# A selective scan: one product in three moved from TensorE and VectorE to GpSimd, and the steps around the scan placed anew

**Trace summary.** How to read it: one execution, slowest core, us unless ns; L and a number is a source line. 1 busy time by engine, 2 the same in 40 slices (tenths; PEclk the granted TensorE clock), 3 DMA queues, 4 the chain that set the end, 5 groups by cost and what they waited for, 6 DMA issues and landing times. The chain is left out here.

```text
span 9340.3 us, 119914 instructions
## 1 busy us (share of the span) xinstructions
PE 8565.4 (92%) x31456; PEld 3075.6 (33%) x31456; DVE 7836.0 (84%) x10019; ACT 5816.2 (62%) x9630; POOL 5548.0 (59%) x2593
## 2 busy tenths in 40 slices
PE   0999999999999999999999999999987979979998
PEld 0222222222222222222222222222223545545554
DVE  5588989888899988888889888888995757758888
ACT  0566666666666666666666666666654645546666
POOL 0467666766677666766677666766674533333333
PEclk9999999999999999999999999999978989999999
DMA  9344444444444444444444444444446875555553
GB/s 264 110 149 148 151 146 148 147 152 144 142 149 153 152 142 153 147 149 143 147 150 152 144 143 151 147 148 142 148 148 145 196 188 150 151 135 126 135 135 88
DMA packets 736741, 1391.47 MB, mean 149 GB/s; under 512 B 40929, under 2 KB 209121, under 8 KB 725698
## 3 DMA queue, kind: packets, MB, share of 16 engines
q1 hardware_dynamic: 715586, 1279.72, 45.4%
q10 hardware_dynamic: 18944, 82.78, 2.4%
q0 software_dynamic: 1792, 25.17, 0.7%
HBM read 1145.35 MB, written 242.16 MB: 149 GB/s over the span
## 5 line engine op out<-in xcount | busy, mean ns | idle before, releaser
L721 POOL TENSOR_TENSOR p<-h,c_t 128x1024 f32<-128x1024 f32 x1536 | 3745.5, 2443 | 2092.8 <-DVE h L681 2083.6
L681 DVE TENSOR_TENSOR_SCAN h<-da,hst,ps_x 128x512 f32<-128x512 f32 x3072 | 3753.7, 1264 | 193.4 <-ACT da L575 182.6
L575 ACT ACTIVATE da<-dtb,a_neg 128x512 f32<-128x512 f32 x3072 | 2045.0, 714 | 1046.3 <-DVE h L681 930.6
L674 DVE TENSOR_TENSOR ps_x<-ps_x,b_t 128x512 f32<-128x512 f32 x3072 | 1975.7, 689 | 422.8 <-PE ps_x L388 418.5
L388 PE MATMUL ps_x<-dtx,xsel 32*128 32x512 f32 x6144 | 1767.0, 652 | 146.9 <-DVE h L681 146.7
L388 PE MATMUL ps_pp<-xin,taps 96*128 96x512 f32 (+1 forms) x4608 | 1708.7, 609 | 39.7 <-DMA xin<-xn_chunks 39.7
L388 PEld LDWEIGHTS ps_pp<-xin,taps 96*128 96x128 f32 (+1 forms) x4608 | 559.4, 162 | 1153.5 <-issue 1067.2
L388 PEld LDWEIGHTS ps_x<-dtx,xsel 32*128 32x128 f32 x6144 | 465.9, 185 | 1399.9 <-DVE h L681 825.5
L388 PE MATMUL ps_pp<-xa,wm 128*128 128x512 f32 (+3 forms) x2048 | 748.2, 680 | 120.7 <-ACT xa L564 53.3
L388 PE MATMUL ps_y<-p,ysel 128*32 128x512 f32 x6144 | 834.7, 616 | 6.4 <-POOL p L721 6.4
L575 ACT ACT_TABLE_LOAD x441 | 565.8, 1283 | 26.1 <-DMA dtb<-dt_rows 14.2
(11 more groups left out here) (148 smaller groups left out, 11390.3 us busy)
## 6 DMA issues: line engine op xcount, KB each, us to landing
dtb<-dt_rows SPq DMA_DIRECT2D x3072, 256.0 KB
dt_rows<-dt SPq DMA_DIRECT2D x64, 768.0 KB, 3.8
b_xt<-in_x SPq DMA_DIRECT2D x32, 1536.0 KB, 12.8
b_dl<-delta_chunks SPq DMA_DIRECT2D x32, 1536.0 KB, 17.4
spectrum<-b_fa SPq DMA_DIRECT2D x128, 384.0 KB, 6.0
b_at<-spectrum SPq DMA_DIRECT2D x64, 768.0 KB, 8.9
spectrum_back<-b_dt ACTq DMA_DIRECT2D x32, 1536.0 KB, 5.1
b_dd<-spectrum_back SPq DMA_DIRECT2D x64, 768.0 KB, 13.9
```

The costliest lines, as they stand in the source:

```text
L575: ins = nc.scalar.activation(da[:, s % 2, j, :], dtb[:, s % NDT, j, :], ACT.Exp, scale=a_neg[:, 2 * s + j:2 * s + j + 1])
L674: nc.vector.tensor_tensor(bu[:, j, :], bu[:, j, :], b_t[:, par, b, :], ALU.mult)\
L681: ins = nc.vector.tensor_tensor_scan(h[:, s % NH, j, :], da[:, s % 2, j, :], bu[:, j, :], hst[:, 2 * s + j:2 * s + j + 1], ALU.mult, ALU.add)
L721: return nc.gpsimd.tensor_tensor(out, a, b, op)
```

**Old kernel.**

| | us |
|---|---|
| Time, median of 3 | 9333.42 (9322.9 to 9336.13) |
| The profiled execution: its own time | 9342.01 |
| The profiled execution: span | 9340.3 |
| TensorE busy (whole span) | 8565.4 (92%) |
| VectorE busy | 7836.0 (84%) |
| ScalarE busy | 5816.2 (62%) |
| GpSimd busy | 5548.0 (59%) |

**Reference program.**

```python
xm = silu(conv1d(xm) + c1_b)
dbl = einsum('bld,ed->ble', xm, xp_w)          # 12 columns for dt, 16 for B, 16 for C
dt = softplus(einsum('blr,dr->bld', dt_r, dt_w) + dt_b)
A = -exp(A_log)
def step(h, inp):
    dt_t, x_t, B_t, C_t = inp
    da = exp(dt_t[..., None] * A)
    h = da * h + (dt_t * x_t)[..., None] * B_t[:, None, :]
    return h, einsum('bdn,bn->bd', h, C_t)
y = ys + xm * Dp
y = y * silu(z)
```

**Change tried.** In every third unit (`by_pool`) the spread rows of dt*x come by DMA out of a new store in DRAM (`dx_rows`) into `dxb`, and GpSimd multiplies them by B there, two units ahead of their use. TensorE's and VectorE's products for that unit fall away, and ScalarE writes the unit's decay into the free `ps_x`, so that VectorE's scan reads the decay from PSUM and the product from SBUF. The projections to B, C and dt are laid out as blocks of rows and columns that stand side by side in the array; the copy of their result goes from VectorE to ScalarE, and the last addition of softplus from GpSimd to VectorE. The steps ahead of the scan are placed in other units, mostly one or two later, and ScalarE loads the table of the exponential right after the steps that use another.

```diff
+NDX = 2
+UD, UP = 16, 8
+def by_pool(s):
+    return s % 3 == 2
+def before(s):
+    return s - s // 3
...
# DMA (SyncE)
+                def load_dx(V, sv, pv):
+                    tile, m, slot = sv // 8, sv % 8, sv // 3 % NDX
+                    wait(sp, h_ready, V - 5)
+                    for j in range(2):
+                        row = 32 * (2 * (m % 2) + j) + 8 * (m // 2)
+                        sp.dma_start(dxb[:, slot, j, :],
+                                     dx_rows[pv, tile, row:row + 8, :].unsqueeze(1).to_broadcast([8, NS, TC]))\
+                            .then_inc(dx_in[slot], 16)
...
                         if S and s + AHEAD < UN:
                             load_dt(U + AHEAD, s + AHEAD, par)
+                            if by_pool(s + AHEAD):
+                                load_dx(U + AHEAD, s + AHEAD, par)
...
+                        if pre and s == 20:
+                            wait_step(sp, DX, i1, "x")
+                            sp.dma_start(dx_rows[1 - par].rearrange("t p c -> p t c"), dtx[:, 1 - par, :, :])\
+                              .then_inc(dx_stored, 16)
...
# TensorE
-                CONV_AT = [0, 0, 2, 5, 9, 12, 15, 18, 22, 26, 30, 33, 36]
+                CONV_AT = [0, 3, 6, 9, 12, 15, 18, 22, 26, 31, 36]
...
-                            wait(pe, h_ready, U - 1)
-                            for j in range(2):
-                                row = 32 * (2 * (m % 2) + j)
-                                ins = mm(ps_x[:, s % 2, j, :], xsel[row:row + 32, m // 2, :],
-                                         dtx[row:row + 32, par, tile, :], True, True)
-                            ins.then_inc(x_ready, 1)
+                            if not by_pool(s):
+                                wait(pe, h_ready, U - 1)
+                                for j in range(2):
+                                    row = 32 * (2 * (m % 2) + j)
+                                    ins = mm(ps_x[:, s % 2, j, :], xsel[row:row + 32, m // 2, :],
+                                             dtx[row:row + 32, par, tile, :], True, True)
+                                ins.then_inc(x_ready, 1)
...
-                            for n in T:
-                                ins = mm(bank_a[0:C, :], xpw[:, n, :], xs[:, nx, n, :], n == 0, n == 2)
-                            ins.then_inc(PE.sem, 1)
+                            mm(bank_a[0:64], xpw[:, 0, :], xs[:, nx, 0, :], True, False)
+                            mm(bank_a[64:128], xpw[:, 0, :], xs[:, nx, 1, :], True, False)
+                            mm(bank_a[0:64], xpw[0:64, 1, :], xs[0:64, nx, 2, :], False, True)
+                            mm(bank_a[64:128], xpw[64:128, 1, :], xs[64:128, nx, 2, :], False, True).then_inc(PE.sem, 1)
...
# ScalarE
-                ZG_AT = {10: (0, 1), 12: (2, 3, 4), 16: (5,)}
-                XA_AT = (16, 19)
+                ZG_AT = {11: (0, 1), 13: (2, 3, 4), 17: (5,)}
+                XA_AT = (17, 20)
...
-                                ins = nc.scalar.activation(da[:, s % 2, j, :], dtb[:, s % NDT, j, :], ACT.Exp,
+                                at = ps_x[:, s % 2, j, :] if by_pool(s) else da[:, s % 2, j, :]
+                                ins = nc.scalar.activation(at, dtb[:, s % NDT, j, :], ACT.Exp,
                                                            scale=a_neg[:, 2 * s + j:2 * s + j + 1])
...
+                            if s == 7:
+                                wait_step(act, PE, i1, "xp")
+                                wait_step(act, PE, i1 - 1, "dt2")
+                                wait(act, bc_stored, 32 * i1)
+                                nc.scalar.activation(xp[:, :], bank_a, ACT.Copy).then_inc(AC.sem, 1)
...
+                        if (pre and (s in (0, 5) or s in ZG_AT)) or (conv and s in XA_AT):
+                            nc.scalar.preload_act_table_set("natural_log_exp_and_others")
...
# VectorE
-                            for j in range(2):
+                            if by_pool(s):
+                                decay, bu = px, dxb[:, slot, :, :]
+                                wait(dve, u_pool, r * UP + (s // 3 + 1))
+                            else:
+                                decay, bu = da[:, s % 2, :, :], px
+                                wait(dve, x_ready, done + 1)
+                            for j in range(0 if by_pool(s) else 2):
                                 nc.vector.tensor_tensor(bu[:, j, :], bu[:, j, :], b_t[:, par, b, :], ALU.mult)\
                                   .then_inc(u_ready, 1)
...
-                                nc.vector.tensor_copy(xp[:, :], bank_a[0:C, :]).then_inc(DV.sem, 1)
...
+                            if s == 17:
+                                wait_step(dve, PO, i1, "l")
+                                nc.vector.tensor_tensor(dt_[:, :, :], dt_[:, :, :], lg[:, :, :], ALU.add)\
+                                  .then_inc(DV.sem, 1)
+                            if s == 18:
+                                wait_step(dve, DV, i1, "d")
                                 nc.vector.tensor_tensor(dtx[:, nx, :, :], dt_[:, :, :], xs[:, nx, :, :], ALU.mult)\
                                   .then_inc(DX.sem, 1)
...
# GpSimd
+                            if by_pool(s + 2):
+                                v = s + 2
+                                slot, b = v // 3 % NDX, v // 8 if v < 16 else v % 2
+                                wait(pool, dx_in[slot], (r * (UP // NDX) + v // 3 // NDX) * 32 + 32)
+                                tt(dxb[:, slot, :, :], dxb[:, slot, :, :],
+                                   b_t[:, par, b:b + 1, :].to_broadcast([128, 2, TC]), ALU.mult).then_inc(u_pool, 1)
+                            wait(pool, h_ready, U + 1)
...
-                            if s == 16:
-                                wait_step(pool, PO, i1, "l")
-                                tt(dt_[:, :, :], dt_[:, :, :], lg[:, :, :], ALU.add).then_inc(PO.sem, 1)
```

More of the change, by code:

```diff
@@ L194, in sem @@
             return ctx.enter_context(nc.semaphore(name))
-        win = sb("win", [C, 3, 128])
-        taps = sb("taps", [C, 9, 3, 128])
-        wgate = sb("wgate", [C, 3, 128])
+        win = sb("win", [C, DI])
+        taps = sb("taps", [C, 9, DI])
+        wgate = sb("wgate", [C, DI])
         wm = sb("wm", [128, 2, 6, 128])
@@ L202, in scan_stage @@
         wout = sb("wout", [128, 3, C])
-        xpw = sb("xpw", [128, 3, C])
-        dtw = sb("dtw", [C, 3, 128])
+        xpw = sb("xpw", [128, 2, 64])
+        dtw = sb("dtw", [128, 2, 128])
         cols = sb("cols", [128, 3, 6])
@@ L226, in scan_stage @@
         lg = sb("lg", [128, 3, TC])
-        xp = sb("xp", [C, TC])
+        xp = sb("xp", [128, TC])
         hst = sb("hst", [128, 3 * NS])
@@ L232, in scan_stage @@
         dtb = sb("dtb", [128, NDT, 2, TC])
+        dxb = sb("dxb", [128, NDX, 2, TC])
         p = sb("p", [128, NPR, 2, TC])
@@ L255, in _ @@
                     sp.dma_start(flat, w[name]).then_inc(s_w, 16)
-                for k in range(3):
-                    sp.dma_start(taps[:, :, k, :], w["conv"][k:k + 1].to_broadcast([C, 9, 128])).then_inc(s_w, 16)
-                sp.wait_ge(s_w, 16 * 16)
+                sp.dma_start(taps[:, :, :], w["conv"].to_broadcast([C, 9, DI])).then_inc(s_w, 16)
+                sp.wait_ge(s_w, 14 * 16)
             @block.vector
             def _(dve):
-                dve.wait_ge(s_w, 16 * 16)
+                dve.wait_ge(s_w, 14 * 16)
                 for t in range(9):
-                    nc.vector.tensor_tensor(taps[:, t, :, :], taps[:, t, :, :], win[:, :, :], ALU.mult)
+                    nc.vector.tensor_tensor(taps[:, t, :], taps[:, t, :], win[:, :], ALU.mult)
                 for n in range(3):
@@ L274, in _ @@
             def _(act):
-                act.wait_ge(s_w, 16 * 16)
+                act.wait_ge(s_w, 14 * 16)
                 av = a_neg[:, :]
@@ L285, in scan_stage @@
         dt_in = [sem(f"dt_in{i}") for i in range(NDT)]
+        dx_stored = sem("dx_stored")
+        dx_in = [sem(f"dx_in{i}") for i in range(NDX)]
+        u_pool = sem("u_pool")
         stored = sem("stored")
@@ L301, in scan_stage @@
         AX = Steps(sem("act_conv"), "xa0 xa1 xa2")
-        DV = Steps(sem("dve_pre"), "keep xp m")
+        DV = Steps(sem("dve_pre"), "keep m d")
         DX = Steps(sem("dve_dtx"), "x")
-        PO = Steps(sem("pool_pre"), "e l d")
+        PO = Steps(sem("pool_pre"), "e l")
         PEQ = Steps(sem("pe_post"), "mo0 mo1 mo2 op0 op1")
@@ L350, in body @@
                             load_dt(U + AHEAD, s + AHEAD, par)
[L351 to L356, removed]
+                            if by_pool(s + AHEAD):
+                                load_dx(U + AHEAD, s + AHEAD, par)
+                        if pre and s == 9:
+                            wait_step(sp, AC, i1, "xp")
+                            for b in range(2):
```

(88 more changed lines are left out.)

66 lines of the change are left out of this document (27 added, 39 removed).

**Outcome.** New time over old: 1.0056, so slower.

| | us | against before |
|---|---|---|
| Before, median of the runs beside it | 9334.77 | |
| After, median of 4 (9368.3 to 9403.29) | 9388.0 | ratio 1.0056, 95% interval 1.0041 to 1.007 |
| Forecast | 8880 (8690 to 9130) | |

The other five are short stretches of the DMA's work and of the clock.

What follows compares the result with a forecast made beforehand. It took TensorE and GpSimd, both at about 88 us a run, to bound the scan; with 7.6 us lost, a run takes 95.6 us. Saving 7.1 us in each of 64 runs, about 455 us, gave 8880 us, between 8690 and 9130.

Steps and rivals of the forecast that it cites:

- VectorE takes over the addition at 1.73 us: Scan stage: VectorE loses sixteen products and a copy, gains the 1536-wide addition at 1.73 us; about 81 us a run.
- loss above the busiest engine 7.6 us a run: Scan run: time lost above the busiest engine, 4.4 us before, taken as 7.6 with TensorE and GpSimd level.
- TensorE has 88 us of work a run: Scan stage: TensorE falls from 98.3 to about 88 us, losing 8.9 of spreading products and perhaps 1 on projections.
- a run of the kernel before takes 102.7 us: Scan stage before: 101 units pass in 432 us, so a run of 24 units takes 102.7 us.
- the forecast gain of 7.1 us a run: Scan stage: 7.1 us saved in each of 64 runs, a run then taking 95.6 us.
- GpSimd has about 88 us: Scan run: GpSimd gains eight products, loses one 3.46 us addition and is stretched by VectorE; about 88 us, from 70.6.
- its product 2.44 us: Scan stage: each of the eight products a run that GpSimd gains takes 2.44 us.
- the scan with its decay in PSUM 1.264: VectorE's scan still has one operand in PSUM and should keep its 1.264 us.
- The way to the other side: GpSimd becomes the limit, 32 large products a run stretched to 3.0 us: 106 us a run, about 9545 us; slower 0.11.
- the 455 forecast for the whole change: Whole kernel: 7.1 us saved a run times 64 runs, about 455 us.

**Why the prediction was wrong.**

The kernel came out 0.6% slower, 9388 us, where 8880 was forecast. The main cause is what the moved work does to VectorE's operations with both inputs in SBUF. VectorE runs the recurrence, and between the 24 units of a run it has operations of 1536 columns of that kind; the change moved one more there, the last addition of softplus. Such an operation waits until a GpSimd operation ends, sometimes the first and sometimes the third or fifth in a row, and the recurrence behind it stands; the change made GpSimd dense (busy 69% of the scan before, 84% after). Units 17 to 19 of a run took 22.5 us instead of 13.4. That VectorE waits for GpSimd there is shown by one wait that makes GpSimd pause until the addition is done: nothing else altered, the addition fell from 3.88 to 1.76 us and the kernel from 9388 to 9223 us; with the loads spread over 16 transfers as well, the same wait took it from 9548 (addition 8.5 us) to 8989 us. The second brake is the DMA, and it works against the first: with late rows GpSimd has gaps and the addition is shorter; with the rows in time it is longer. So the pause alone won 165 us, the 16 transfers alone lost 160, and both together won 399 of the 508 us by which the forecast was missed. The other 109 us stay open; with both edits the addition still waits about 3 us a run for GpSimd's step before it, and TensorE's mean granted clock is still 0.92.

Point by point:

- **Forecast: VectorE takes over the addition at 1.73 us, about 81 us of work a run.** This is the step that failed. The 1.73 us was read from a VectorE operation beside which a GpSimd product had stretched to 3.78 us; I took that as a cost to GpSimd alone. With GpSimd dense it is VectorE that waits: 3.06 us for GpSimd's step before it, then 3.88 for the addition, in the recurrence's own list. VectorE was busy 87.7 us a run (5489 of 6600 us, times 105.4). The Trainium skill, page "SBUF — State Buffer", section "SBUF: two separate sides", says that GpSimd and a VectorE operation with two SBUF inputs share a port pair as an exclusive lock: the one that starts first has it for the whole instruction. The traces agree: in every run here the stretched operations with two SBUF inputs end about 1.6 us after a GpSimd operation's end, at durations from 2.0 to 12.0 us.
- **Forecast: loss above the busiest engine 7.6 us a run, with no term for the DMA.** No row gave the 7.6 us. The run of 105.4 us stands 16.8 above the 88.6 for which GpSimd is busy. The rows of every third unit, which now come by DMA, raised the DMA's traffic from 15.5 to 20.5 MB a run. The share of 0.44 had looked half idle, but it was the share of 16 engines, and these loads use 8: 20.5 MB at about 200 GB/s are 102 us of a run of 105.4, 7 to 10 transfers were under way for 89.9 us of it, and GpSimd waited about 9 us a run for rows (35.5 us in 432). The Trainium skill, page "DMA: Bandwidth & Descriptors", section "Why a DMA increments its semaphore by 16 and not by 1", says that a transfer runs on the largest number of engines up to 16 that divides the outermost dimension of both its sides, which is 8 here. The traces agree: with an outermost dimension of 16, 15 to 18 transfers were under way for 64.4 us of a run, two short stretches ran at 246 and 247 GB/s, and the waits for rows were gone. Alone this made the kernel slower (9548 us), for the reason above; with GpSimd's pause in place it gained 234 us (9223 to 8989).
- **Forecast: TensorE has 88 us of work a run.** It was busy 96.8 (6062 of 6600 us, times 105.4). The forecast took full clock for granted. At a mean granted clock of 0.90, with levels of 1.2 and 2.4 GHz, it ran at the low level for (1 − 0.90) / 0.5 = 20% of the scan, 4% before. In the stretch that was looked at it fell after TensorE had stood idle behind VectorE's stall (busy for 3.57 of 10 us from 3034 to 3044, with one wait of 4.48 us; then a clock of 0.60 from 3044 to 3058). At half speed for a fifth of a run it does, as an estimate, 10 us less work, about what the change had taken from it. That the low clock follows from VectorE's stalls is argued and not shown: no run altered the clock by itself.
- **Forecast: a run of the kernel before takes 102.7 us.** That was counted from 101 units in a window of 432 us, which holds no whole number of runs; over 56 whole runs the trace has 105.0. The engines' work in a run was scaled from the same 102.7, so it is about 2% low; the forecast gain of 7.1 us a run hardly changes by it.
- **Forecast: GpSimd has about 88 us, its product 2.44 us, the scan with its decay in PSUM 1.264.** Right: 84% of 105.4 us is 88.6, and the kernel after shows 2.35 and 1.263 us.
- **The way to the other side was named as GpSimd stretched to 3.0 us an operation.** GpSimd's own products were hardly stretched on the mean (2.44 to 2.52 us); the costly waiting was VectorE's.
- **The parts apart.** With every unit's product made by TensorE and VectorE as before and the rest of the change left in, the kernel took 9592 us. So the new way of every third unit, by DMA and GpSimd, gained 204 us on top of that rest, less than half of the 455 forecast for the whole change, and the rest lost 248 against 9344 before. Which of the moved steps make up those 248 us is open beyond VectorE's operations: units 17 to 19 took 17.7 us there, against 13.4, with the product dt*x at 3.58 us instead of 1.73, and units 6 to 16 took 49.2, against 47.5.
- **The gain that was there.** With both brakes off (GpSimd's pause, loads on 16 transfers) the run takes 99.4 us, 5.6 less than before where 7.1 was forecast, and the kernel 8989 us. Loads on 16 transfers gain the kernel before 1.1% too (9240 us), so what the change and the pause add beside such loads is 9240 to 8989, 2.7%.

So the moved addition is only the first operation that was caught. Moving it back to GpSimd, alone, gave 9420 us: unit 18 fell from 10.5 to 3.5 us, but rows were later still and units 20 to 23 rose from 12.9 to 17.3. With loads on 16 transfers too it was 9255 us: there the next such operation of VectorE, the product dt*x, took up to 12.04 us. A pause of GpSimd for that product was not tried.

**What to carry to other kernels.**

In this kernel, work moved to GpSimd was paid for by VectorE's operations with both inputs in SBUF: list those that stand in the chain that sets the pace, and try a pause of GpSimd for each, or an operand in PSUM, as the scan has here (1.26 us before and after; no run tried that for the addition). A DMA share that stands still at half can be a ceiling and not slack, as here: look at the outermost dimension of the loads, and take the bytes as a term of the sum (20.5 MB at 200 GB/s, 102 us a run). Where two brakes cover for each other, taking one away shows little or a loss; try them crossed before a theory is dropped.

**What the runs showed of the hardware that was not expected.**

- A waiting VectorE operation does not always get the next turn: with the loads on 16 transfers it waited through three GpSimd operations in a row (8.51 us), and in the kernel with the addition on GpSimd through five (12.04 us), and ran when GpSimd had none to start. In the kernel after it got in after one product (3.89 us), and the next product, which followed at once, was held up instead. What decides that was not tried.
- An operation of VectorE with one SBUF input and constants, 1536 columns of f32, was stretched too: 0.935 us without GpSimd's added products and 1.645 us with them.
- Twice the transfers did not give twice the rate: 8 gave about 200 GB/s at a share of 0.52, and 16 gave 246 to 247 GB/s in the two stretches shown, at shares of 0.92 and 1.06 (a packet counts whole in the stretch in which it starts). The busiest 11 us between 3000 and 3432 us reached 288 GB/s.
